# Border between graph attention and routed experts: routing of the last rows reordered over 22 expert tiles

**Profiler page.** The page is one execution under the profiler, slowest core; times in us unless marked ns, Lnnn a source line. Parts: engine busy times, 40 slices in busy tenths (PEclk is TensorE's granted clock), DMA queues, the critical chain, the costliest instruction groups (busy, mean ns, idle before and its releaser), DMA issues.

```text
span 444.4 us, 13873 instructions
## 1 busy us (share of the span) xinstructions
PE 394.3 (89%) x4218; PEld 330.4 (74%) x4218; DVE 371.9 (84%) x1063; ACT 321.3 (72%) x809; POOL 272.1 (61%) x375
## 2 busy tenths in 40 slices
PE   0887799999999999999999999999599889999910
PEld 0555699999999999999999999999365656666600
DVE  4989997999999999999999998979878557777716
ACT  1676767787877777778878787777478868888810
POOL 4544834466758585758576675867266776666630
PEclk9999999999999999999999999999989999999965
DMA  8600479757675766676766768020324544333149
GB/s 228 246 0 2 130 244 328 259 192 221 196 253 177 259 191 213 192 218 215 244 212 229 230 196 265 23 79 25 76 78 132 127 113 107 80 84 90 33 131 332
DMA packets 47752, 73.87 MB, mean 166 GB/s; under 512 B 5690, under 2 KB 29887, under 8 KB 47716
## 3 DMA queue, kind: packets, MB, share of 16 engines
q1 hardware_dynamic: 40884, 58.22, 43.4%
q0 software_dynamic: 5568, 13.24, 8.3%
q10 hardware_dynamic: 1264, 1.97, 1.2%
HBM read 60.29 MB, written 10.69 MB: 160 GB/s over the span
## 4 chain that ended last, share of the span: by engine, by line
PE 65%; DVE 13%; issue 8%; SPq 4%; DMA 3%; POOL 3%; ACT 2%; POOLq 0%; ACTq 0%; DVEq 0%
PE o_ps L685 16%; PE o_ps L686 8%; PE bank L657 8%; PE bank L652 8%; PE bank L653 8%; PE bank L654 8%; POOL expert_rows L578 3%; PE bank L781 2%; DVE ss L1036 2%; SPq L340 1%; PE bank L794 1%; PE bank L783 1%; PE bank L782 1%; DVE p_lo L1070 1%; DMA x_sb<-in_x_dram 1%
## 5 line engine op out<-in xcount | busy, mean ns | idle before, releaser
L685 PE MATMUL o_ps<-f_aug,p_hi 128*128 128x257 f16 x676 | 130.9, 273 | 2.0 <-DVE p_lo L1070 2.0
L902 ACT ACTIVATE p_hi<-bank 128x512 f16<-128x512 f32 x169 | 101.0, 598 | 41.4 <-PE bank L657 40.2
L1070 DVE TENSOR_TENSOR p_lo<-bank,p_hi 128x512 f16<-128x512 f32 x169 | 115.3, 683 | 12.9 <-ACT bank L905 11.0
L686 PE MATMUL o_ps<-f_aug,p_lo 128*128 128x129 f16 x676 | 121.8, 219 | 0.0
L905 ACT ACTIVATE bank<-bank 128x512 f32<-128x512 f32 x169 | 100.8, 596 | 0.0
L652 PE MATMUL bank<-qk_hi 128*128 (+1 forms) x338 | 92.0, 272 | 2.7 <-DVE mask L1063 2.7
L657 PE MATMUL bank<-id,mask 128*128 128x128 f16 x676 | 93.0, 219 | 0.0
L654 PE MATMUL bank<-qk_hi,qk_lo 128*128 (+1 forms) x338 | 92.1, 273 | 0.0
L653 PE MATMUL bank<-qk_lo,qk_hi 128*128 (+1 forms) x338 | 92.1, 272 | 0.0
L1063 DVE TENSOR_SCALAR mask<-adj_sb 128x512 f16<-128x512 int32 x169 | 87.8, 524 | 3.3 <-DMA adj_sb<-in_adj_dram 3.3
L578 POOL DMA_INDIRECT expert_rows<-adj_sb,y_idx x67 | 65.6, 979 | 25.8 <-issue 22.8
(11 more groups left out here) (179 smaller groups left out, 824.9 us busy)
## 6 DMA issues: line engine op xcount, KB each, us to landing
adj_sb<-in_adj_dram SPq DMA_DIRECT2D x24, 768.0 KB, 5.0
adj_sb<-in_adj_dram SPq DMA_DIRECT2D x12, 1024.0 KB, 5.0
adj_sb<-in_adj_dram SPq DMA_DIRECT2D x12, 767.0 KB, 5.9
w_raw<-in_L_ffn_w_dram POOLq DMA_DIRECT2D x12, 512.0 KB, 5.2
adj_sb<-routed_rows SPq DMA_DIRECT2D x67, 65.0 KB
rows<-f_half SPq DMA_DIRECT2D x24, 128.0 KB, 4.4
out_dram<-x_sb SPq DMA_DIRECT2D x5, 320.0 KB, 4.2
qk_hi<-expert_rows SPq DMA_DIRECT2D x4, 320.0 KB, 7.0
```

Of the source, the lines that this page charges most:

```text
L685: nc.tensor.matmul(o_ps[:, a, 0:LO + D], p_hi[:, b, at], f[:, 0:LO + D], start=first, stop=False)
L686: last = nc.tensor.matmul(o_ps[:, a, 0:D + 1], p_lo[:, b, at], f[:, 0:D + 1], start=False, stop=final)
L902: nc.scalar.activation(p_hi[:, b, :], bank[b][:, :], ACT.Exp).then_inc(p_hi_done, 1)
L1070: nc.vector.tensor_tensor(p_lo[:, b, :], bank[b][:, :], p_hi[:, b, :], ALU.subtract).then_inc(p_lo_done, 1)
```

**Timings so far.**

| what | value |
|---|---|
| time, median of 3 runs | 446.17 us (444.89 to 447.34) |
| profiled execution | 446.4 us, span 444.4 us |
| busy over the span: PE, DVE, ACT, POOL | 89%, 84%, 72%, 61% |
| 310 to 315 us: PE, DVE, ACT, POOL busy; granted clock | 3.79, 3.72, 2.15, 2.73 us; 1.00 |
| 315 to 320 us | 2.28, 4.42, 2.99, 0.00 us; 1.00 |
| 320 to 325 us | 3.85, 4.69, 2.34, 1.82 us; 0.73 |
| 325 to 330 us | 4.92, 3.60, 4.39, 3.88 us; 0.93 |
| 350 to 360 us (twice as long) | 7.05, 5.41, 6.04, 7.56 us; 1.00 |
| 380 to 400 us (four times as long) | 20.00, 15.06, 17.36, 14.07 us; 1.00 |

**Reference program.**

```python
# x: (3327, 128) f32, adj: (3327, 3327) int32; Wq, Wk: (128, 128)
f  = layernorm(x)
Qn = cos_normalize(f @ Wq.T);  Kn = cos_normalize(f @ Wk.T)
att = softmax(where(adj > 0, Kn @ Qn.T, -9e15), axis=1)
prop = att @ f
m = (adj.sum(1) > 0)[:, None]
x = x + 0.5 * (m * prop + (1 - m) * f) + 0.5 * f

f2 = layernorm(x)                                # experts: 16, hidden 256, top 2
probs = softmax(f2 @ gate_w + gate_b)
top_probs, top_idx = top_k(probs, 2);  top_probs /= top_probs.sum(-1)
dispatch = sum over the two of one_hot(top_idx) * top_probs
y_e = (silu(f2 @ w1[e]) * (f2 @ w2[e])) @ w3[e]
x = x + sum over e of y_e * dispatch[:, e]
```

**Modification.** In the last chunk the statistics of chunk 11 (`G - 2`), its norm and the transposes of its split rows each come one step earlier, and the table of the first tiles a step or so later. The gate weight of chunk 11 moves from ScalarE's Exp to a power on GpSimd; ScalarE loads Silu's table ahead of its last copy out of PSUM. In the expert tiles the chain of the last chunk's rows, which stood in tiles 0 to 15, is spread over tiles 0 to 21, with chunk 11's places and tails first. ScalarE copies the transposed rows of tiles 1 to 22 instead of 2 to 18. SyncE reads the padding addresses eight at a time, the tile addresses of tiles 19 to 26 in one lot and those of 27 to 34 ahead of the waits for the stores, and stores two paddings behind each row load instead of ahead of it.

```diff
-    BY_ACT = range(2, 19)
-    PADS_AT = 17
+    BY_ACT = range(1, 23)
+    PADS_AT = 19
...
-            def store_padding(e):
+            def load_ends(e):
                 _, ends = nc.values_load_multi_w_load_instructions(
-                    ends_i[0:1, e:e + 2], ...
+                    ends_i[0:1, e:e + E // 2], ...
+                return ends
+            def store_padding(ends):
                 for end in ends:
                     sp.dma_start(routed[bass.ds(end, P), :], pad_rows[:, :]).then_inc(pad_stored, 16)
...
             load_tiles(8, 0, PADS_AT - 8)
+            at = load_values(mybir.EngineType.SP, 0, PADS_AT, EARLY - PADS_AT, (E + 1) * REGION - P)
             sp.wait_ge(ends_ready, 1)
             for t in range(PADS_AT, EARLY):
-                if t < PADS_AT + E // 2:
-                    store_padding((t - PADS_AT) * 2)
-                load_tiles(t, t % 8, 1)
+                k = t - PADS_AT
+                if k % 4 == 0 and k < E // 2:
+                    ends = load_ends(k * 2)
+                load_rows(t, t % 8, at[k])
+                if k < E // 2:
+                    store_padding(ends[k % 4 * 2:k % 4 * 2 + 2])
+            sp.wait_ge(sched_done, 2)
+            at = load_values(mybir.EngineType.SP, 0, EARLY, 8, (E + 1) * REGION - P)
             sp.wait_ge(rows_stored, 16 * 4 * G)
             sp.wait_ge(spare_stored, 16)
             sp.wait_ge(pad_stored, 16 * E)
-            sp.wait_ge(sched_done, 2)
-            with sp.Fori(0, (SLOTS - EARLY) // 8) as turn:
+            for k in range(8):
+                load_rows(EARLY + k, (EARLY + k) % 8, at[k])
+            with sp.Fori(1, (SLOTS - EARLY) // 8) as turn:
                 load_tiles(turn * 8 + EARLY, EARLY % 8, 8)
...  GpSimd
+            def gate_power(c):
+                pool.wait_ge(gap_ready, c + 1)
+                nc.gpsimd.tensor_tensor(small[:, 8, :], euler[:, :], small[:, 7, :], ALU.pow).then_inc(gate_exp, 1)
+
             c = G - 1
-            last_rstd(c)
+            gate_power(c - 1)
             scatter_rows(c - 1, 0)
             scatter_rows(c - 1, 1)
...
             for t in range(EARLY):
                 store_rows(t, t % YB)
                 if t == 1:
-                    pool.wait_ge(gap_ready, c + 1)
-                    nc.gpsimd.tensor_tensor(small[:, 8, :], euler[:, :], small[:, 7, :], ALU.pow).then_inc(gate_exp, 1)
-                if t == 5:
+                    last_rstd(c)
+                if t == 8:
+                    gate_power(c)
+                if t == 12:
                     scatter_rows(c, 0)
-                if t == 6:
+                if t == 13:
                     scatter_rows(c, 1)
...  TensorE, last chunk
                         if last and u == 8:
+                            transpose_f2(c - 1)
+                        if last and u == 9:
+                            pe.wait_ge(f2t_done, c)
                             transpose_slots(1)
-                        if last and u == 9:
+                        if last and u == 10:
                             pe.wait_ge(sched_done, 1)
-                            transpose_f2(c - 1)
...  TensorE, expert tiles: i == 4, 5, 6, 14 become 8, 9, 12, 20
-                if i == 4:
+                if i == 8:
                     transpose_f2(G - 1)
-                if i == 5:
+                if i == 9:
                     gate_logits(G - 1)
-                if i == 6:
+                if i == 12:
                     ranks(G - 1)
-                if i == 14:
+                if i == 20:
                     transpose_slots(2)
...  ScalarE
+            nc.scalar.activation(small[:, 11, :], neg_half[:, 0:2], ACT.Silu)
             evacuate(G - 1)
-            exp_gate(G - 2)
-            nc.scalar.activation(small[:, 11, :], neg_half[:, 0:2], ACT.Silu)
...
-                if i == 4:
+                if i == 8:
                     copy_f2t(G - 1)
                 expert(i, i % YB)
-                if i == 7:
+                if i == 9:
                     last_rows(G - 1)
...  VectorE, last chunk
                 if at == (5, 0):
+                    stats_begin(G - 2)
+                    stats_end(G - 2)
+                if at == (6, 0):
                     sum_tiles()
                     find_experts()
-                if at == (6, 0):
-                    stats_begin(G - 2)
-                    stats_end(G - 2)
-                    find_bases()
                 if at == (7, 0):
-                    find_rows()
-                if at == (8, 0):
                     epilogue_norm(G - 2)
                     split_norm(G - 2)
-                if at == (9, 0):
+                if at == (8, 0):
+                    find_bases()
+                    find_rows()
+                if at == (10, 0):
                     copy_slots(1, 0)
...  VectorE, expert tiles: last_mix() is cut into last_weights, last_shares and last_sum
             for i in range(EARLY):
                 if i not in BY_ACT:
                     copy_rows(i, i % 8)
+                gate_and_split(i, i % 8)
                 if i == 0:
-                    last_mix()
+                    places_begin(G - 2); places_end(G - 2); tails_begin(G - 2); tails_end(G - 2)
-                if i == 1:
-                    stats_begin(G - 1); stats_end(G - 1); tails_begin(G - 2); tails_end(G - 2)
-                gate_and_split(i, i % 8)
-                if i == 1:
-                    places_begin(G - 2); places_end(G - 2)
+                # i == 1 last_weights, 2 last_shares, 3 last_sum, 4 stats of G - 1
# moved: take_tiles 4 -> 5; norm of G - 1 2 -> 6, split 2 -> 7; route 5 -> 10, one-hot 5 -> 11;
#        places and region_ends 7 -> 13; tails and last_destinations 8 -> 14;
#        count_tiles 9 -> 15, sum_tiles 10 -> 16, find_experts 11 -> 17, find_bases 12 -> 18,
#        find_rows 13 -> 19, copy_slots(2) 15 -> 21
```

**Forecast.** It took TensorE's 67 tiles and GpSimd's scatters and stores, side by side, as the bound. TensorE's terms gave 6.5 to 9 us, GpSimd's stream some 5; it took 7 us off the end: 439.2 us, range 435.5 to 443.8.

**After the run.** New time over old: 0.9915, so faster.

The changed kernel took 441.88 us (median of 4 runs, 441.45 to 443.02) against 446.19 us, a ratio of 0.9915 with a 95% interval of 0.9888 to 0.9942. By the ratio it is 0.85%, about 3.8 us, faster; the two medians lie 4.3 us apart.

What follows compares the result with a forecast made beforehand.

Steps and rivals of the forecast that it cites:

- the gain of the front: On TensorE before the steady tiles: most of 2.0 us (low parts), mostly 1.8 us (tile 1's copy), perhaps 1 to 2 us (clock).
- SyncE goes from 2.55 to about 1.6 us a tile: SyncE's tile loads with two paddings each: reads in lots cut 2.55 to 1.6 us; about 2 of TensorE's 3.2 us go.
- three table reads: SyncE, 354.50 to 357.05 us: table reads said to stand, with two paddings, between one tile's load and the next, 2.55 us.
- a new wait for tile 27: TensorE at tile 27: the rest of the 3.2 us row waits stays, since the second table now comes at tile 21.
- Most of the 2.0 us of waits for low parts in the last chunk goes: TensorE, last chunk: split rows' transposes a step earlier, ahead of ScalarE's last exponentials, remove most of 2.0 us.
- The 1.8 us for tile 1's copy mostly go: TensorE at tile 1's copy behind VectorE's mixing sum: ScalarE copies instead, Silu's table already loaded; 1.8 us mostly go.
- 1 to 2 us come back from the stretch in which the granted clock was 0.73: TensorE's low-clock stretch: perhaps 1 to 2 us are regained along with the 1.8 us copy wait.
- Both streams must start earlier for the end to move: TensorE's tiles and GpSimd's scatters and stores, border to last store: both must start earlier; GpSimd about 5 us before 323.75.
- its stream allows some 5 us: GpSimd's scatters and stores: allow the end some 5 us earlier, more where stores go faster than 1.40 us.
- The power added there: GpSimd, at its scatters' start: one more power costs about 0.8 us.
- The way to the slower side: Longer chain waits for GpSimd's power behind store 8; tile 27 stands about 8 us, time 449 us; chance of slower 0.03.

**Why the prediction was right in direction and too large in size.**

The main cause of the gain is SyncE's pace from the region ends to tile 27's rows. A row load with its two paddings went from 2.55 us to 1.62 us (on average, with SyncE's other waits, from 2.63 to 1.85 us), because the padding addresses and the tile addresses are read in lots and no longer once per tile. With this part alone the kernel took 443.1 us against 445.42 us (0.9948), and TensorE no longer waited for rows at all; with everything but this part it took 447.05 us against 445.42 us (1.0040). The earlier, denser front is worth something only together with it, about 1.5 us by the ratios 0.9948 and 0.9915, whose intervals overlap a little: it brings tile 20 some 3 us earlier (52.39 to 49.35 us after a common mark in the last chunk), but it also lets SyncE begin the paddings 4.6 us later (42.3 us after that mark, from 37.8), and at the old pace the rows then come too late.

The forecast was 439.2 us, with 435.5 to 443.8 as its range, and 441.88 us was measured: a gain of 4.3 us by the medians, 3.8 us by the ratio, where 7 were forecast. The forecast added the gain of the front (waits for low parts, for a copy, and a low clock) to that of SyncE's loads, as if each stood by itself. They do not add up: alone, SyncE's part won 2.3 us and the rest lost 1.6 us, and together they won about 4. Its points:

- *SyncE goes from 2.55 to about 1.6 us a tile, and of the 3.2 us of waits for rows about 2 go.* Right: 1.62 us where nothing else held SyncE, and the waits at tiles 22 to 27 fell from 3.2 to 0.96 us (0.29, 0.37 and 0.30). The "three table reads" of the forecast are two reads, of three addresses in all.
- *The rest is a new wait for tile 27, because the second table comes late.* The wait is there, its cause was wrong. The table was copied at 353.00 us, and tile 27's load went out at 359.54 us. What is between them is the last paddings, issued to 357.1 us, then SyncE's own read of eight addresses of that table, 1.72 us (357.19 to 358.91 us), which the forecast left out, and a wait of 0.35 us; in the run with four idle powers behind GpSimd's ninth store the trace puts this wait, 0.5 us there, down to the landing of the paddings. With the region ends two tiles earlier and the paddings left at tile 19 the waits at tiles 24 to 26 were gone and the kernel took 440.6 us (0.9876, against 0.9915 for the change), but tile 27's load went out no earlier than in the changed kernel with four idle powers in GpSimd's gap ahead of its first scatter (58.74 and 58.72 us after the mark).
- *Most of the 2.0 us of waits for low parts in the last chunk goes.* Mis-sized: 1.0 us went. The split norm did come earlier, but the search for the bases and rows, moved behind it, now holds up one low part by itself (0.66 us at 313.33 us).
- *The 1.8 us for tile 1's copy mostly go.* That wait shows no longer, but the forecast left out what the same edit delayed: the table of the first tiles is copied 1.0 us later after the mark, and TensorE now waits 0.67 us for tile 0's rows, 0.36 us for VectorE's copy of tile 0 and 0.88 us for tile 2's rows. Of the front's 3.8 us, the two terms together, 1.0 us was won at the last product of attention and 1.5 us at tile 3. The 3.70 us won by tile 7 hold a gain that the forecast did not count: TensorE goes from tile 6 to tile 7 in 1.58 us instead of 2.82, as the ranks of the last rows, with a wait of 0.71 us for VectorE's one-hot rows, no longer stand there. Some 0.7 us of it are given back by tile 20.
- *1 to 2 us come back from the stretch in which the granted clock was 0.73.* Not in the profiled execution: the clock from 320 to 325 us was 0.67, between the levels of 1.2 and 2.4 GHz. In the run with the powers behind GpSimd's ninth store, whose front is the same, it was 1.00, and TensorE took 2.84 us from tile 2 to tile 4 where the changed kernel's trace has 3.90 us. So the term is 1.1 us, and one execution has it and another not. How busy TensorE was in the 5 us ahead does not tell them apart: 2.91 us in the changed kernel and 3.08 us in that run, but 3.09 us with a clock of 0.71 behind it in the run with the last rows' chain two tiles earlier. Of the changed kernel's four timed executions the two with a mean clock of 0.978 and 0.979 took 441.45 and 441.72 us, the two with 0.975 took 442.05 and 443.02 us. The stretch in the two traces:

```profile
320.00:325.00 5.00, 5.00 (x29) 2.97 (x29) 3.13 (x11) 3.05 (x13) 3.76 (x4) 0.67 0.52 120
```

```profile
320.00:325.00 5.00, 4.98 (x40) 2.94 (x39) 4.33 (x14) 4.43 (x19) 4.00 (x4) 1.00 0.52 130
```

These are the stretch's busy times (length, PE, PE's loads, DVE, ACT, POOL, then the granted clock, the DMA share and GB/s), first of the changed kernel and then of that run.

- *Both streams must start earlier for the end to move, GpSimd's by about 5 us.* It did start 4.4 us earlier, and its last store came 4.4 us earlier, but the one does not make the other. With SyncE's part alone GpSimd started where it always had and the end still came earlier; with all but that part it started 4.4 us earlier and the end did not; and 2.65 us of idle work put in front of its stores from the tenth on left the time at 441.92 us. The step that failed let GpSimd's start bound the end ("its stream allows some 5 us"), though the forecast had rightly put the 1.40 us between stores down to TensorE. GpSimd's own pace is 1.29 us, so its backlog shrinks by 0.11 us a tile and is gone 40 us before the end. The power added there took 0.72 us, in time in which GpSimd waited for VectorE anyway.
- *The way to the slower side, 449 us, by a late second table.* It did not come, but its kind is real: with SyncE's old pace behind the longer chain TensorE waited 8.0 us for rows, 6.2 us of it from tile 21 on, and the kernel lost 0.4%.

What stays open: the changed kernel with SyncE's old part was 0.4% slower than the kernel before in the timed runs, while its trace has tile 27 and the last store level with it; and with SyncE's part alone the last store comes 3.96 us earlier by the traces, where the timed runs have 2.3 us. Both differ by about 1.6 us in the same direction. That the one trace of the kernel before is of a slower execution (446.4 us, against a median of 445.42) may account for about 1 us of it; the rest is unexplained. Open too is whether the chain two tiles earlier is worth 0.4% or nothing, since the intervals (0.9855 to 0.9897 and 0.9888 to 0.9942) overlap, and which edit of the front brings what, since they were run only together.

**What to carry to other kernels.**

When an in-order queue feeds the engine that sets the pace, cost it like an engine: its time per item, here 2.55 us against 1.40 us for TensorE, times the items behind its last wait. Work that is spread out to make the front denser moves that last wait later, so the front's gain is only kept if the queue behind it is shortened too. Moving that wait two tiles earlier won nothing where the row loads behind it moved with it (441.94 us). Two streams that both shift by the same amount are not cause and effect until one has been shifted alone, and a delay meant as a test must be put where the engine has no idle time.

**What the runs showed of the hardware.**

Reading addresses into SyncE's registers is a cost of its own, and it is not one price per address. SyncE's reads of the tile table before and after, and of the padding ends after (ns min/median/max, first and last start us), in that order:

```profile
L263 SPq TENSOR_LOAD <-slot_table x18: 279/410/1883, 313.2 to 399.7; - x18
```

```profile
L263 SPq TENSOR_LOAD <-slot_table x9: 682/1673/1742, 314.7 to 396.3; - x9
```

```profile
L336 SPq TENSOR_LOAD <-ends_i x2: 527/528/529, 342.0 to 349.1; - x2
```

Eight padding ends cost 0.53 us in one read, about as much as two did before (0.47 to 0.58 us); eight tile addresses cost 1.67 us, eleven in one read 1.25 us (at 320.97 us in the changed kernel), and a single one 0.28 us at the least. What sets the price was not measured. The Trainium skill ("DMA: Bandwidth & Descriptors", section "Latency and other measured facts") gives a floor of about 600 ns for such a load. These traces do not agree: 279 ns is below it, and so are the 527 ns for eight.
